# Graph network with experts: from the node stage of layer 0 to layer 1's table, as one program

**Trace summary.** One profiled execution on the slowest core, in us unless ns is written; L12 is line 12 of the kernel. 1 busy time (PEld: TensorE's weight loads), 2 busy tenths in 40 slices (PEclk: granted clock), 3 DMA queues, 4 the chain that ended last, 5 costly groups with the idle time before them and its releaser, 6 DMA issues. The chain is left out here.

```text
span 3590.7 us, 82254 instructions
## 1 busy us (share of the span) xinstructions
PE 3010.8 (84%) x22670; PEld 2264.2 (63%) x22670; DVE 2564.2 (71%) x8319; ACT 2271.7 (63%) x8782; POOL 2151.1 (60%) x2225
## 2 busy tenths in 40 slices
PE   7399999999999762799955489999898998964998
PEld 5266666666666552699944366666666666633998
DVE  6388787887878774444436388888888888785777
ACT  3276677776777431333413398898888888863665
POOL 3677777777777066566631677777777777362000
PEclk9699899999999755899978699999999999856999
DMA  7655555555554452322238555555555555152222
GB/s 182 137 141 140 135 135 143 135 139 138 135 140 121 138 161 89 93 82 77 82 130 244 150 147 146 142 140 145 139 139 144 140 139 139 49 175 77 68 68 66
DMA packets 534324, 460.39 MB, mean 128 GB/s; under 512 B 315227, under 2 KB 457169, under 8 KB 533899
## 3 DMA queue, kind: packets, MB, share of 16 engines
q0 software_dynamic: 90400, 250.88, 24.9%
q1 hardware_dynamic: 443499, 204.62, 22.9%
HBM read 378.90 MB, written 76.27 MB: 127 GB/s over the span
## 5 line engine op out<-in xcount | busy, mean ns | idle before, releaser
L872 POOL DMA_INDIRECT e1g<-rows,srcE x832 | 835.7, 1004 | 260.1 <-issue 250.6
L1139 DVE TENSOR_TENSOR acc<-acc,ps 128x384 f32 x1664 | 901.7, 542 | 119.9 <-PE ps L1164 79.9
L872 POOL DMA_INDIRECT e0g<-rows,srcE x832 | 809.3, 973 | 260.7 <-issue 248.7
L1151 ACT ACTIVATE e1msg<-e1g,e1wt 128x32 f32<-128x32 f32 x4160 | 903.3, 306 | 49.5 <-PE ps L1164 46.2
L1151 ACT ACTIVATE e0msg<-e0g,e0wd 128x64 f32<-128x64 f32 x2704 | 687.9, 334 | 80.7 <-PE ps L1164 65.4
L1163 PE MATMUL ps<-e1onehot,e1msg 128*128 128x128 f32 x3328 | 593.2, 302 | 74.4 <-DVE e1msg L1113 35.7
L1163 PE MATMUL ps<-e0onehot,e0msg 128*128 128x128 f32 x3328 | 627.7, 314 | 8.5 <-issue 1.9
L1163 PEld LDWEIGHTS ps<-e1onehot,e1msg 128*128 128x128 f32 x3328 | 452.7, 197 | 182.0 <-DVE acc L1139 109.7
L1163 PEld LDWEIGHTS ps<-e0onehot,e0msg 128*128 128x128 f32 x3328 | 467.4, 203 | 119.0 <-issue 65.4
L1164 PE MATMUL ps<-e0onehot,e0wt 128*4 128x128 f32 x1664 | 336.1, 286 | 0.0
L1164 PE MATMUL ps<-e1onehot,e1wt 128*8 128x128 f32 x1664 | 333.6, 283 | 0.0
(11 more groups left out here) (347 smaller groups left out, 4811.1 us busy)
## 6 DMA issues: line engine op xcount, KB each, us to landing
e0relrow<-rel_rows SPq DMA_DIRECT2D x52, 512.0 KB
e1relrow<-rel_rows SPq DMA_DIRECT2D x52, 512.0 KB
ex_xs<-xs SPq DMA_DIRECT2D x56, 257.0 KB
e0g<-rows,srcE POOLq DMA_INDIRECT x832
e0edw<-edst SPq DMA_DIRECT2D x832, 3.0 KB
e1g<-rows,srcE POOLq DMA_INDIRECT x832
e1edw<-edst SPq DMA_DIRECT2D x832, 6.0 KB
t_ya<-yab SPq DMA_DIRECT2D x24, 512.0 KB, 7.7
```

Source lines behind the costliest of these rows:

```text
L872: nc.gpsimd.indirect_dma_start(g[:, u, j, :], None, k.rows, bass.IndirectOffsetOnAxis(ap=row, axis=0),).then_inc(S(f"gathered{u}"), 16)
L1139: nc.vector.tensor_tensor(window, window, aggr[j % NSLOT], ALU.add).then_inc(S("added"), 1)
L1151: last = nc.scalar.activation(msg[:, j % NSLOT, h * DH:(h + 1) * DH], g[:, u, j, h * DH:(h + 1) * DH], ACT.Copy, scale=weight(u, j)[:, h, :])
```

**Timings so far.**

| what | value |
|---|---|
| time, median of 3 runs | 3598.5 us (3596.16 to 3601.96) |
| time of the profiled execution | 3592.45 us |
| its span | 3590.7 us |
| busy PE / DVE / ACT / POOL | 84% / 71% / 63% / 60% |
| nodes0, first load to last scatter | 1212.13 to 1409.8 us |
| route, clear of the accumulator by GpSimd (L1866) | 1424.45 to 1440.5 us |
| route, VectorE's first four operations (L1883 to L1887) | end between 1440.3 and 1440.6 us |
| route, tables written (L1911) | 1447.9 us |
| experts, TensorE's first to last work | 1458.57 us to about 1838 us |
| table1, first load to last store issued | 1857.83 to 1994.6 us |
| edges of layer 1, first gather | 2000.71 us |

**Reference program.**

```python
# N = 6250 nodes of D = 256 values; 106250 edges, sorted by destination
x = x + L0_gnn(layernorm(x), dist, W, w_att_src, w_att_dst, src, dst)      # 4 heads
x = x + L0_ffn(layernorm(x))
x = x + L1_gnn(layernorm(x), src, dst, W, attn_l, attn_r)                  # 8 heads
x = x + L1_ffn(layernorm(x))

# L0_ffn: 8 experts, each node goes to its best two
logits = (layernorm(x) * gamma + beta) @ Wr + br
top_vals, top_idx = top_k(logits, 2);  w = softmax(top_vals)
y = sum over e of w_full[e] * (gelu((xn @ W1[e]) + b1[e]) @ W2[e] + b2[e]) # 256 -> 512 -> 256

# each gnn: ft = feat @ W; e = leaky(a_src[src] + a_dst[dst]); softmax of e over
# the edges of a destination; out[dst] += ft[src] * weight
```

**Modification.** The stages nodes0 (now dispatch), route, experts and table1 become one program, middle: each engine goes through its parts without a barrier, and semaphores stand where a buffer or a result is handed over. Buffers of stages that now overlap have hand-picked addresses in one arena, and some buffers of the experts lie in the third plane of the accumulator. GpSimd's clear of the whole accumulator falls away; ScalarE clears two planes in 56 pieces in the experts and the used part of the third in pieces in table1. The expert weights are loaded behind the groups 3 to 10 of nodes, the node stage begins with two groups of two blocks, and layer 1's edge tables are stored by begin and loaded during the experts.

```diff
@@ emit
-                k.w1 = k.sb("f0w1", [P, E, KD, HID])
-                k.w2 = k.sb("f0w2", [P, E, KH, D])
...
-                k.stage(nodes0)
-                ffn0(k)
...
-            k.stage(table1)
+                k.sb("arena", [P, (AT_END - 4 * 5 * TILES) // 4])
+                k.w1 = k.at("f0w1", AT_W1, [P, E, KD, HID])
+                k.w2 = k.at("f0w2", AT_W2, [P, E, KH, D])
...
+                k.stage(middle)
             k.stage(edges, 1)
@@ begin: two more stores, of what table1 made again before
+                        sp.wait_ge(S("step"), PREP + 1)
+                        sp.dma_start(k.rel, k.relE[:, :]).then_inc(S("kept"), 16)
+                        sp.dma_start(k.start, k.n0[:, :]).then_inc(S("kept"), 16)
@@ nodes0 is now dispatch
-    groups = row_groups(N)
+    groups = [(0, 2, 0), (2 * P, 2, 0)] + [(row + 4 * P, full, tail) for row, full, tail in row_groups(N - 4 * P)]
...
-                for e in range(E):
-                    sp.dma_start(k.w1[:, e, :, :], a["L0_ffn_W1"][e]...).then_inc(S("w"), 16)
-                    sp.dma_start(k.w2[:, e, :, :], a["L0_ffn_W2"][e]...).then_inc(S("w"), 16)
                 for g in range(NGRP):
                     keep(g)
...
+            if 3 <= g < 3 + E:
+                e = g - 3
+                sp.dma_start(k.w1[:, e, :, :], a["L0_ffn_W1"][e]...).then_inc(S("w"), 16)
+                sp.dma_start(k.w2[:, e, :, :], a["L0_ffn_W2"][e]...).then_inc(S("w"), 16)
...
+        with nc.allow_non_contiguous_dma("256 words of each, once"):
+            for dst, src in consts:
+                act.dma_start(dst, src).then_inc(S("consts"), 16)
@@ the wait for the scatters moves from GpSimd to the queue that loads the tiles
+    def landed(sp):
+        sp.wait_ge(S("w"), 32 * E)
+        for g in range(NGRP - Y0RING, NGRP):
+            sp.wait_ge(S(f"sent{g % Y0RING}"), sent_upto(g))
@@ the stages, one after the other on each engine
+def middle(k):
...
+        @block.sync
+        def _(sp):
+            send_sync(sp)
+            tile_early(sp)
+            route_sync(sp)
+            send_landed(sp)
+            route_landed(sp)
+            sp.wait_ge(k.sem("rt_tables"), 1)
+            tile_sync(sp, 0, EARLY)
+            table_early(sp)
+            tile_sync(sp, EARLY, NT)
+            table_first_x(sp)
+            tile_landed(sp)
+            table_sync(sp)
...
+        @block.gpsimd
+        def _(pool):
+            send_gpsimd(pool)
+            tile_gpsimd(pool)
+            table_gpsimd(pool)
+
+        @block.vector
+        def _(dve):
+            send_vector(dve)
+            route_vector(dve)
+            tile_vector(dve)
+            table_vector(dve)
@@ route
-            nc.gpsimd.memset(k.acc[:, :, :], 0.0).then_inc(S("cleared"), 1)
-            pool.wait_ge(S("cleared"), 1)
...
+        dve.wait_ge(k.sem("n0_run"), k.routed)
...
+        dve.sem_inc(S("tables"), 1)
@@ experts
+    spare = k.acc[:, KD, :]
+    PIECE = -(-PADN // NT)
...
+    b2 = view(spare, 0, E, D)
+    w1p = k.at("ex_w1p", AT_NODES, [P, 2, 2, KD, HID], F32R)
+    hT = view(spare, E * D + 2 * SUB * D, 2, KH, ROWS_OF_TILE)
+    out = view(spare, E * D, 2, SUB, D)
...
+        def clear(t):
+            cols = slice(t * PIECE, min(PADN, (t + 1) * PIECE))
+            nc.scalar.copy(k.acc[:, 0:KD, cols], k.zero[:, :]...to_broadcast([P, KD, cols.stop - cols.start])).then_inc(S("cleared"), 1)
+
+        act.wait_ge(k.sem("rt_tables"), 1)
+        act.wait_ge(k.sem("n0_w"), 32 * E)
+        act.wait_ge(k.sem("n0_turned_in"), NB)
+        act.wait_ge(k.sem("n0_y"), NB)
+        k.rows_kept(act)
...
             for t in range(NT):
                 gelu(t)
                 ...
+            clear(t)
@@ table1
-        loads = [(dE[:, :], a["dst_e"]), (n0E[:, :], a["n0"].to_broadcast([P, TILES])),
-                 (n0raw[:, :], a["n0"]), (k.srcE[:, :], a["src_e"]),
-                 (k.single_row[:, :], k.single), (k.first_row[:, :], k.first)]
+    loads = [(k.srcE[:, :], a["src_e"]), (k.relE[:, :], k.rel), (k.n0[:, :], k.start),
+             (k.single_row[:, :], k.single), (k.first_row[:, :], k.first)]
...
+    def first_x(sp):
+        sp.wait_ge(k.sem("ex_up"), 2 * NT)
+        for g in range(XRING):
+            load_x(sp, g)
...
+        sp.wait_ge(k.sem("ex_w1p"), NT)
+        for g in range(XRING):
+            load_y(g)
...
+        pe.wait_ge(S("w"), 32)
+        pe.wait_ge(k.sem("ex_evicted"), NT)
...
-                nc.vector.tensor_tensor(k.relE[:, :], dE[:, :], n0f[:, :], ALU.subtract).then_inc(S("step"), 1)
...
+        def clear(m):
+            cols = slice(m * CLEAR, min(PADN, (m + 1) * CLEAR))
+            if cols.start < PADN:
+                nc.scalar.copy(k.acc[0:H, KD, cols], k.zero[0:H, :].to_broadcast([H, cols.stop - cols.start])).then_inc(S("cleared"), 1)
```

More of the change, by code:

```diff
@@ new lines, in early, with load_x @@
+    def early(sp):
+        sp.dma_start(wsb[:, :, :], a["L1_gnn_W"].rearrange("(h p) n -> p h n", p=P)).then_inc(S("w"), 16)
+        sp.dma_start(attsb[:, :, :], a["att1"].rearrange("(h p) n -> p h n", p=P)).then_inc(S("w"), 16)
+        sp.dma_start(wext[:, :, 0:D], a["L1_gnn_W"].rearrange("(h p) n -> p h n", p=P)).then_inc(S("wcopy"), 16)
+        for dst, src in loads:
+            sp.dma_start(dst, src).then_inc(S("again"), 16)
+    def load_x(sp, g):
+        u = g % XRING
+        sp.dma_start(tile_of_group(xb[:, u], g), rows_of_group(k.x1, g)).then_inc(S(f"x{u}"), 16)
@@ new lines, in vector, with sums, stats, rows @@
+    def vector(dve):
+        nc.vector.memset(zpad[:, :], 0.0).then_inc(S("zpad"), 1)
+        def sums(g):
+            u = g % XRING
+            dve.wait_ge(S(f"x{u}"), 48 * (g // XRING + 1))
+            dve.sem_inc(S("pause"), 1)
+            for j in range(2):
+                for b, n in enumerate(sizes[g]):
+                    last = nc.vector.scalar_tensor_tensor(xb[0:n, u, b, :], ya[0:n, j, u, b, :], k.share[0:n, first_block[g] + b, j:j + 1],
+                                                          xb[0:n, u, b, :], ALU.mult, ALU.add)
+                last.then_inc(S("half" if j == 0 else "sum"), 1)
+                dve.wait_ge(S("half" if j == 0 else "sum"), g + 1)
+                dve.sem_inc(S("pause"), 1)
+        def stats(g):
+            u = g % XRING
+            for b, n in enumerate(sizes[g]):
+                last = nc.vector.bn_stats(st[0:n, u, b, :], xb[0:n, u, b, :])
+            last.then_inc(S("stats"), 1)
+            dve.wait_ge(S("stats"), g + 1)
+            dve.sem_inc(S("pause"), 1)
+            for b, n in enumerate(sizes[g]):
+                last = nc.vector.bn_aggr(mv[0:n, u, b, :], st[0:n, u, b, :])
+            last.then_inc(S("var"), 1)
+        def rows(g):
+            u, n, count = g % XRING, sizes[g][0], len(sizes[g])
+            dve.wait_ge(S("root"), g + 1)
+            nc.vector.reciprocal(mv[0:n, u, 0:count, 1:2], mv[0:n, u, 0:count, 1:2]).then_inc(S("rstd"), 1)
+            dve.wait_ge(S("rstd"), g + 1)
+            if g >= TRING:
+                dve.wait_ge(S("turned"), first_block[g - TRING + 1])
+            dve.sem_inc(S("pause"), 1)
+            for b in range(count):
+                nc.vector.tensor_scalar(xn[0:n, g % TRING, b, :], xb[0:n, u, b, :], mv[0:n, u, b, 0:1], mv[0:n, u, b, 1:2],
+                                        ALU.subtract, ALU.mult).then_inc(S("normed"), 1)
+        dve.wait_ge(S("wTp"), 1)
+        nc.vector.tensor_copy(wT[:, :, :], psW).then_inc(S("wT"), 1)
+        sums(0)
+        stats(0)
+        rows(0)
+        dve.wait_ge(S("attp"), 1)
+        dve.wait_ge(S("wcopy"), 16)
+        nc.vector.tensor_copy(wext[:, :, D:W], psA).then_inc(S("wext"), 1)
+        sums(1)
+        stats(1)
+        for g in range(2, NGRP + 1):
+            if g < NGRP:
+                sums(g)
+                stats(g)
+            rows(g - 1)
+        dve.wait_ge(S("again"), 16 * len(loads))
@@ new lines, in tensor, with turn, project @@
+    def tensor(pe):
+        pe.wait_ge(S("w"), 32)
+        pe.wait_ge(k.sem("ex_evicted"), NT)
+        for m in range(KD):
+            for h in range(KD):
+                last = nc.tensor.transpose(psW[:, m, h * P:(h + 1) * P], wsb[:, h, m * P:(m + 1) * P], k.ident[:, :])
+        last.then_inc(S("wTp"), 1)
+        pe.wait_ge(S("wT"), 1)
+        for h in range(KD):
+            for m in range(KD):
+                last = nc.tensor.matmul(psA[:, h, :], wT[:, m, h * P:(h + 1) * P], attsb[:, m, :],
+                                        start=(m == 0), stop=(m == KD - 1))
+        last.then_inc(S("attp"), 1)
+        def turn(m):
+            g, b = block_of[m]
+            n = sizes[g][b]
+            pe.wait_ge(S("normed"), m + 1)
+            if m >= 3:
+                pe.wait_ge(S("xt"), m - 2)
+            pe.sem_inc(S("pause"), 1)
+            for h in range(KD):
+                last = nc.tensor.transpose(psT[m % 3][:, h, 0:n], xn[0:n, g % TRING, b, h * P:(h + 1) * P], k.ident[0:n, 0:n])
```

(221 more changed lines are left out.)

1189 lines of the change are left out of this document (449 added, 740 removed).

**Effect.** Change in run time: -1.5%.

| what | before | after |
|---|---|---|
| time, median of 4 runs each, taken together | 3597.33 us | 3543.1 us (3536.84 to 3546.65) |
| ratio of the times | | 0.985, interval 0.9827 to 0.9873 |
| span of the profiled execution | 3590.7 us | 3542.4 us |

A forecast was written before the change was run, and what follows sets the result against it. Seams between stages, not one engine, were taken to bound the changed part; 42 + 13 + 6 + 8 = 69 us off 3598.5 gave 3530 us, between 3512 and 3546.

The forecast's parts named there:

- The first seam: Last scatter to first expert tile: tables made during the last scatters leave about 8 us of 50; 42 us off.
- The second seam: Last expert result to layer 1's table's first sum: prefetched weights and x rows leave some 10 of 23 us; 13 off.
- The node stage: Before the first scatter: smaller first groups and later weights start scatters some 12 us sooner; counted as 8 us off.
- The step that named a cause: Node stage: weights loaded later compete with scatters and loads, so 8 us is counted instead of 12.
- The table: Layer 1's table stage: about 3.8 MB fewer loads at 273 GB/s save up to 14 us; counted as 6 off.
- The clear in pieces costs nothing: Accumulator clear: done in pieces, it lands in ScalarE's idle time and costs nothing.
- The strongest way to a slower kernel: TensorE's low clock lasting into 20 expert tiles: about 4.1 us more each, 82 us, time 3611; slower given 0.03.

**Why the prediction was right, and which term made its gain 15 us too large.**

**The main cause.** The time fell by 54.2 us, and the main cause is two closed seams between stages, 54.7 us together: 39.8 between the last scatter and the first expert tile (50.4 us to 10.6), and 14.9 between the last expert result and the first sum of layer 1's table (23.0 to 8.1). Of the rest, the two traces show 22.1 us of gains and 28.5 us of losses, and their spans differ by 48.3 us. The time forecast was 3530 us and the one measured 3543.1, 2.9 us inside the upper end of the range; most of the miss is one term, the table's.

**The first seam, forecast at 42 us, measured 39.8.** The forecast said that the tables would be made while the last scatters go out, and that a landing and a load would be left. The trace shows it: the tables were done 4.3 us before the last scatter was issued. Two runs divide the gain. With the accumulator's clear alone taken from GpSimd and done by ScalarE in pieces, all barriers kept, the kernel took 3582.1 us against 3598.6, and the seam fell by 15 us to 35.2. With the joint program cut in two behind the scatters, and no clear, the seam was 30.2 us. So of the 39.8 us the clear is 15.2; the boundary between the tables and the expert tiles, with what else changed there, 5.0; and the boundary behind the scatters, with the tables made beside them, 19.6. In the kernel before, VectorE's cast of 8 values began 0.04 us after the clear and took 16.03 us, as long as the clear; without the clear the same cast took 0.15 us. The Trainium skill's page "SBUF — State Buffer", section "Who interferes with whom", says that VectorE in a two-port mode and GpSimd share one pair of ports, that the first to issue holds it for its whole instruction, and that the other "fully blocks"; the trace agrees, with these 16.03 us that end within 0.03 us of the clear's end.

**The second seam, forecast at 13 us, measured 14.9.** With the table made a program of its own again, the gap was 28.5 us against 8.1, and the time 3553.7 us against 3543.1. About 7 of those 20.4 us are an order of loads in that kernel, in which all x rows and edge tables go ahead of the first result rows; about 14 are left for the boundary, an estimate from the two starts of the table. And 7.0 us came back behind the first sum, so the seam's worth to the end is less than its length.

**The node stage, forecast at 8 us, measured 5.0.** The first scatter came 16.2 us sooner, where the forecast had 12. But the scatters then took 163.0 us where they had taken 151.8. From the first turn of the accumulator to the last scatter, five kernels with the new node stage took 185.2 to 191.0 us and two with the old one 196.0 and 197.2, so the gain lies between 5 and 12 us, and the size of the term was about right. The step that named a cause was wrong: it held that the weights, loaded amid the scatters, would compete with them. With the weights loaded first again, all else as changed, the scatters took 162.5 us, within the 157.3 to 163.0 of the five kernels with the weights among them, and the last came 11.5 us later, while the times differed by only 6.8, within their noise. With the weights first in both, the stage took 202.5 us against 196.0 in the kernel before, so something else that changed there cost about 6.5 us; the two small first groups are the suspect, and that was not tried.

**The table, forecast at 6 us less, measured 6.8 us more.** This is the term that failed, 12.8 us off where the whole gain was 15 off. The forecast took the table for bound by its bytes, since the DMA engines were 0.83 busy, and priced 3.8 MB of saved loads at the rate seen, 273 GB/s. First to last sum took 113.5 us where it had taken 111.3; kernels whose table queue was not touched range from 109.2 to 113.6, so the saved loads gave nothing. They had run beside VectorE's first sums, at a time when VectorE was busy for 28.8 of 32 us, and with them gone the DMA stood nearly still for 10 us (54 GB/s). What set the pace behind that was SyncE's queue. It issues in order, so the load of a later group stood behind a store that waited for TensorE and ScalarE, and behind the landing of a store just issued. When the loads of the expert results were issued as soon as their buffer was free, ahead of both waits, and nothing else was changed, this stretch fell to 92.3 us and the gain over the kernel before rose from 54.2 to 71.8 us, with the DMA at up to 343 GB/s over 30 us; the queue's waits for the landing fell from 27.4 us to 5.6. Swapping only loads and store gained nothing (112.3 us): the waits for the landing rose to 59.8 us. The other 4.6 us of the miss lie behind the last sum: the way to the next stage's first gather was 25.8 us instead of 21.2. In five kernels where the program before this boundary was a large joint one it was 25.6 to 27.5 us, and in the three where the table was a program of its own 20.5 to 21.2. From the last store issued to that gather it was 11.4 us in the changed kernel and 6.0 with the table a program of its own. So the boundary behind the joint program costs about 5 us more; what in it takes the time was not tried.

The Trainium skill's page "Perfetto Trace Analysis", section "Roofline", has a core's share of the memory at 358 GB/s when both cores of a pair use it, and says that a core alone can pull more. The 343 GB/s over 30 us in the kernel with the result rows loaded early agree with it, and no run here held 358 for so long; the 257 to 273 GB/s of the table were no ceiling.

**The clear in pieces costs nothing: right.** In the kernel before with only that change, the experts took 387.1 us against 386.6. The pieces that the change puts into the table's stage were not tried alone.

**The strongest way to a slower kernel, a clock that stays low into the expert tiles, did not come.** The first 24 products took 4.45 us, the granted clock was 0.50 (the level of 1.2 GHz) from 1395 to 1420 us, 0.61 from 1420 to 1430 us and 1.00 (2.4 GHz) in the ten after it. TensorE's pause before the tiles was 24 us instead of 63, and again only the first 24 products were slow (4.95 us before the change). Of the 4.1 us a tile that the forecast gave to a low clock, its rows show 1.9, for these 24 products; the rest was its estimate.

**Not forecast, and not to be read as effects.** The start to the first gather was 6.3 us longer, where two stores were added, and the stretch behind layer 1's first gather 5.9 us shorter. With unchanged code the first measured 107.6 and 112.2 us in two kernels, and with the added stores 107.0 to 113.9. The second measured 1579.1 to 1590.0 us over eight traces of the same code. The experts took 389.9 us instead of 386.6, and 389 to 391 in all kernels with the joint program; these 3 us seem real, and their cause is open.

**What to carry to other kernels.**

A seam is the place to look when stages are tuned: measure it from the last useful instruction to the first, list what lies in it, and ask which items can run beside the stage before. A stage whose DMA engines are 0.9 busy is not thereby bound by bytes; look in the queue that issues the loads for waits that the loads do not need, before pricing saved bytes at the rate seen. And a load moved ahead is worth only what its stage had to wait for it.

**What the runs showed of the hardware.**

- A clear of 128 x 19134 words by GpSimd took 16.04 us, and VectorE's casts and additions of a few values that were issued beside it took 15.8 to 16.0 us each, where they take 0.15 to 0.2 alone. The four records overlap and end together with the clear, so they are one wait of 16 us and not four.
- The DMA engines' busy share told little of the rate: 0.92 at 257 GB/s, 0.95 at 267 (the kernel before, 1900 to 1950 us), 0.96 at 300 and 0.97 at 313, for transfers of the same sizes.
- From the last store issued to the next program's first gather, 11.4 us passed behind the joint program and 6.0 behind the table's own.
- Loading 8.4 MB beside indirect scatters left the scatters' pace as it was: 157.3 to 163.0 us in five kernels with, 162.5 us without.
